# Pair rows and the rest sum: 32x32 block transposes on VectorE in place of flips on TensorE

**Profiler page.** One profiled execution on the slowest core, in us unless ns is written; L12 is line 12 of the kernel. 1 busy time (PEld: TensorE's weight loads), 2 busy tenths in 40 slices (PEclk: granted clock), 3 DMA queues, 4 the chain that ended last, 5 costly groups with the idle time before them and its releaser, 6 DMA issues.

```text
span 620.8 us, 7741 instructions
## 1 busy us (share of the span) xinstructions
PE 600.4 (97%) x2764; PEld 497.5 (80%) x2764; DVE 292.1 (47%) x391; ACT 182.7 (29%) x250; POOL 154.6 (25%) x142
## 2 busy tenths in 40 slices
PE   6999999998988999999899999989999999999998
PEld 6888888887877888888688888778888888888886
DVE  6523131242222332327645256979677774655242
ACT  2533242322222323215332222533232142112214
POOL 5600000032505172005771003830443440000000
PEclk8999999999989999999999999999999999999999
DMA  6702111122213132222244333522333475322210
GB/s 221 262 34 69 34 55 47 35 89 81 89 46 101 34 103 102 101 96 73 82 157 136 101 101 102 162 77 101 102 102 113 141 240 163 102 77 93 101 69 1
DMA packets 23256, 62.01 MB, mean 100 GB/s; under 512 B 8032, under 2 KB 8160, under 8 KB 23232
## 3 DMA queue, kind: packets, MB, share of 16 engines
q1 hardware_dynamic: 12528, 44.66, 21.5%
q0 software_dynamic: 10368, 16.81, 8.9%
q10 hardware_dynamic: 336, 0.23, 0.1%
HBM read 78.43 MB, written 0.00 MB: 126 GB/s over the span
## 4 chain that ended last, share of the span: by engine, by line
PE 82%; issue 7%; POOL 6%; DMA 4%; DVE 1%; ACT 0%; POOLq 0%
PE gemm L614 26%; PE gemm L618 26%; PE gemm L617 26%; POOL rows L238 6%; DMA rows<-tables,pair_index 3%; PE flip L625 2%; DMA rows<-tables,not_index 1%; PE gemm L663 0%; DMA head_i<-head 0%; PE flip L812 0%; PE flip L663 0%; DVE x L464 0%; ACT nt L294 0%; ACT x L306 0%; POOLq L238 0%
## 5 line engine op out<-in xcount | busy, mean ns | idle before, releaser
L448 DVE TENSOR_TENSOR w_lo<-w_raw,w_hi 128x1024 fp32r<-128x1024 f32 x85 | 103.9, 1224 | 274.6 <-ACT w_hi L284 274.1
L614 PE MATMUL gemm<-x,w_hi 128*128 128x512 f32 x552 | 218.7, 396 | 0.9 <-DVE x L464 0.7
L618 PE MATMUL gemm<-x,w_lo 128*128 128x512 f32 x552 | 215.4, 390 | 0.0
L617 PE MATMUL gemm<-x,w_hi 128*128 128x512 f32 x552 | 215.2, 390 | 0.0
L284 ACT ACTIVATE w_hi<-w_raw 128x1024 fp32r<-128x1024 f32 x85 | 90.1, 1060 | 376.7 <-PE gemm L614 373.6
L238 POOL DMA_INDIRECT rows<-tables,pair_index x96 | 108.7, 1132 | 278.4 <-PE flip L625 249.7
L614 PEld LDWEIGHTS gemm<-x,w_hi 128*128 128x128 f32 x552 | 103.8, 188 | 21.8 <-issue 0.9
L618 PEld LDWEIGHTS gemm<-x,w_lo 128*128 128x128 f32 x552 | 103.7, 188 | 21.8
L617 PEld LDWEIGHTS gemm<-x,w_hi 128*128 128x128 f32 x552 | 103.9, 188 | 20.2
L614 PE MATMUL gemm<-hid,w_hi 128*128 128x512 f32 x256 | 102.2, 399 | 0.0
L618 PE MATMUL gemm<-hid,w_lo 128*128 128x512 f32 x256 | 101.1, 395 | 0.0
(11 more groups left out here) (84 smaller groups left out, 236.4 us busy)
## 6 DMA issues: line engine op xcount, KB each, us to landing
w_raw<-weights SPq DMA_DIRECT2D x85, 512.0 KB, 3.2
rows<-tables,pair_index POOLq DMA_INDIRECT x96, 2.8
rows<-tables,rest_index POOLq DMA_INDIRECT x32, 2.4
nt<-dense_t ACTq DMA_DIRECT2D x3, 32.0 KB, 1.8
nt<-w_dense ACTq DMA_DIRECT2D x3, 32.0 KB, 2.0
head_i<-head SPq DMA_DIRECT2D x1, 86.0 KB, 2.1
rows<-tables,not_index POOLq DMA_INDIRECT x4, 6.0
nt<-tables,not_index POOLq DMA_INDIRECT x4, 5.9
```

What stands on the lines that cost most here:

```text
L448: nc.vector.tensor_tensor(w_lo[:, slot, :], w_raw[:, slot, :], w_hi[:, slot, :].bitcast(F32), ALU.subtract).then_inc(w_ready, 1)
L614: first = nc.tensor.matmul(dst, wh, moving[:, 0, k, :], start=start, stop=False)
L617: nc.tensor.matmul(dst, wh, moving[:, 1, k, :], start=False, stop=False)
L618: return nc.tensor.matmul(dst, wl, moving[:, 0, k, :], start=False, stop=stop)
```

**Timings so far.**

| | before |
|---|---|
| time, median of 3 (lowest to highest) | 623.03 us (619.39 to 627.98) |
| span of the profiled execution | 620.8 us |
| TensorE (PE) busy | 600.4 us, 97%, 2764 instructions |
| VectorE (DVE) busy | 292.1 us, 47% |
| ScalarE (ACT) busy | 182.7 us, 29% |
| GpSimd (POOL) busy | 154.6 us, 25% |
| chain that ended last | PE 82%, issue 7%, POOL 6%, DMA 4%, DVE 1% |
| w_raw<-weights loads | 85 of 512 KB |

**Reference program.**

```python
e = stack([tbl_f[ids[:, f]] for f in range(8)], axis=1)          # (512, 8, 1024)
t = tanh(relu(e[:, not_idx] @ Wn1 + bn1) @ Wn2 + bn2)            # two fields
iv = e.at[:, not_idx, :].set(t)
def pair_fuse(pairs, W1, b1, W2, b2):
    v = concatenate([iv[:, pairs[:, 0]], iv[:, pairs[:, 1]]], axis=-1)   # (512, n, 2048)
    return relu(v @ W1 + b1) @ W2 + b2
# and_pairs: two pairs with Wa; or_pairs: one pair with Wo; remaining: 1 for fields in no pair
z = (and_out.sum(1) + or_out.sum(1) + einsum('bfh,f->bh', iv, remaining)) / count
h = relu(concatenate([z, dense_ctx], 1) @ W_top1 + b_top1)       # 1040 -> 512
h = relu(h @ W_top2 + b_top2)                                    # 512 -> 256
y = h @ W_top3
```

**Change tried.** Pair rows are gathered in quarter rows by groups of 32 examples, four quarters of a row on four quadrants of partitions; with the weights' rows put in a matching order on the host, a transposition of each 32x32 block on VectorE (`turn`) gives the tile without TensorE. `turn` writes `nt` 16 to 23 and `convert` splits two tiles at a time. A whole pair element is turned ahead. The rest sum is moved between quadrants by sixteen copies on GpSimd's queue and turned likewise. The `flip` banks join `gemm`, which has eight banks, and the scratch for GpSimd's DMA descriptors is set to 4096. The functions `stage_tile`, `flip_tile`, `quarter_tile`, `flip_next` and `flip_rest` are gone, with their calls.

```diff
-        nt = sb("nt", [P, 18, B])
+        nt = sb("nt", [P, STAGED + KT, B])
...
-        gemm = ctx.enter_context(nc.psum_tensor("gemm", [P, 4, B], F32))
-        flip = ctx.enter_context(nc.psum_tensor("flip", [P, 4, B], F32))
+        gemm = ctx.enter_context(nc.psum_tensor("gemm", [P, 8, B], F32))
...
-            def gather_quarter(slot, element, q, ):
-
-                dst = rows[:, slot, :].rearrange("p (t w) -> p t w", t=BT)
-                for bt in range(BT):
+            def gather_unit(e, u):
+
+                dst = rows[:, u, :].rearrange("p (g w) -> p g w", w=QW)
+                for i in range(PER_UNIT):
+                    g = PER_UNIT * u + i
                     nc.gpsimd.indirect_dma_start(
-                        out=dst[:, bt, :], out_offset=None, in_=row_quarters,
-                        in_offset=bass.IndirectOffsetOnAxis(ap=pair_index[:, element, q, bt:bt + 1], axis=0),
-                        bounds_check=ROWS * QUARTERS - 1, oob_is_err=False).then_inc(rows_in[slot], 16)
+                        out=dst[:, i, :], out_offset=None, in_=row_quarters,
+                        in_offset=bass.IndirectOffsetOnAxis(ap=pair_index[:, e, g:g + 1], axis=0),
+                        bounds_check=ROWS * QUARTERS - 1, oob_is_err=False).then_inc(rows_in[u], 16)
 
             pool.wait_ge(not_index_done, 1)
             for bt in range(BT):
@@ -247,30 +249,28 @@
                 gather_rows(not_rows_1[:, bt, :], not_index[:, 1, bt:bt + 1], not_rows_in)
             pool.wait_ge(index_done, 1)
 
-            for q in range(QUARTERS):
-                for e in range(2):
-
-                    pool.wait_ge(flipped, KT if q == 0 else T_AND_A + 2 * (2 * q - 1) + e + 1)
-                    gather_quarter(e, e, q)
-
-            for stage, t0 in ((1, T_AND_B), (2, T_OR)):
-                for unit in range(8):
-                    q = unit % 4
-                    if unit >= 4:
-                        pool.wait_ge(flipped, t0 + 2 * q + 2)
-                    elif stage == 1:
-                        pool.wait_ge(flipped, T_AND_A + 15 + unit if unit < 2 else KT)
+            for e in range(PAIR_ELEMENTS):
+                for u in range(BT):
+                    if e == 0:
+                        pool.wait_ge(flipped, KT)
                     else:
-                        pool.wait_ge(flipped, T_AND_B + 8 + 2 * q + 2)
-                    gather_quarter(q, 2 * stage + unit // 4, q)
+                        pool.wait_ge(turned, BT * (e - 1) + u + 1)
+                    gather_unit(e, u)
...
+            pool.wait_ge(rest_added, FIELDS * BT)
+            for a in range(P // SQ):
+                for q in range(QUARTERS):
+                    pool.dma_start(rows[SQ * q:SQ * q + SQ, :, QW * a:QW * a + QW],
+                                   rest_rows[SQ * a:SQ * a + SQ, :, QW * q:QW * q + QW]).then_inc(rest_shuffled, 16)
...
-            def pair_tile(t, stage, e, k):
-
-                place = dve.value_load(source_i[0:1, (2 * stage + e) * KT + k:(2 * stage + e) * KT + k + 1],
-                                       min_val=0, max_val=17 * B)
-                src = nt[:].rearrange("p t b -> p (t b)")[:, bass.ds(place, B)]
-                dve.wait_ge(staged, t - T_AND_A + 1)
-                if stage == 0:
-                    dve.wait_ge(activated, G_NOT2 + 2 * k + 2)
+            def turn(e, u):
+
+                dve.wait_ge(rows_in[u], rows_pair(e))
+                dve.wait_ge(x_ready, X_FIRST + HALVES * e)
+                nc.vector.transpose(
+                    out=nt[:, STAGED:, u * P:(u + 1) * P].rearrange("p k (g c) -> p g k c", c=SQ),
+                    in_=rows[:, u, :].rearrange("p (g k c) -> p g k c", g=PER_UNIT, c=SQ)).then_inc(turned, 1)
+
+            def convert(e, j):
+
+                place = dve.value_load(source_i[0:1, e * HALVES + j:e * HALVES + j + 1],
+                                       min_val=0, max_val=(STAGED + KT - 2) * B)
+                src = nt[:].rearrange("p t b -> p (t b)")[:, bass.ds(place, 2 * B)]
+                dve.wait_ge(turned, BT * (e + 1))
+                if e < 2:
+                    dve.wait_ge(activated, G_NOT2 + 4 * j + 4)
                     dve.wait_ge(w_begun, NOT2 + 1)
+                elif e % 2 == 1 and j == HALVES - 1:
+                    dve.wait_ge(summed, G_AND_A + KT * (e // 2))
                 else:
-                    dve.wait_ge(x_used, 16 * (stage - 1) + 8 * e + k + 1)
-                split(src, x[:, e, 0, k, :], x[:, e, 1, k, :], his[0], x_ready)
+                    dve.wait_ge(x_used, (2 * HALVES - 1) * (e // 2 - 1) + HALVES * (e % 2) + j + 1)
+                part = x[:, e % 2, :, 2 * j:2 * j + 2, :].rearrange("p s k b -> p s (k b)")
+                split(src, part[:, 0, :], part[:, 1, :], his[0], x_ready)
                 his[0] += 1
 
+            for u in range(BT):
+                turn(0, u)
             for m in range(KT):
                 weight_lo(NOT2 + m + 2, m % 2)
-                for e in range(2):
-                    pair_tile(T_AND_A + 2 * m + e, 0, e, m)
+                if m % 2 == 1:
+                    convert(0, m // 2)
+            for u in range(BT):
+                turn(1, u)
...
-                add_hidden_out(m, m % 4, G_AND_B + m)
+                add_hidden_out(m, m, G_AND_B + m)
 
             def or_out(m):
                 hidden_out(1, m, G_OR + m)
 
-            def next_tiles(stage, t0):
+            def next_tiles(e):
+
                 def extras(n):
-                    if n >= 12:
-                        for s in range(4 * (n - 12), 4 * (n - 12) + 4):
-                            pair_tile(t0 + s, stage, s // KT, s % KT)
+                    if n < 2:
+                        convert(e + 1, 2 * n)
+                        convert(e + 1, 2 * n + 1)
+                    if n == 8:
+                        for u in range(BT):
+                            turn(e + 2, u)
+                    if n in (13, 14):
+                        convert(e + 2, 2 * (n - 13))
+                        convert(e + 2, 2 * (n - 13) + 1)
+                    if n == 15:
+                        for u in range(BT):
+                            turn(e + 3, u)
                 return extras
...
             def rest_sums(n):
 
+                if n < 2:
+                    convert(5, 2 * n)
+                    convert(5, 2 * n + 1)
+                    return
+                if n < 4:
+                    h = 4 * (n - 2)
+                    first, second = (nt[:, k:k + 4, :].rearrange("p t b -> p (t b)") for k in (h, KT + h))
+                    chained_step(nc.vector.tensor_scalar(first, first, sc[:, 0:1], None, ALU.mult))
+                    chained_step(nc.vector.scalar_tensor_tensor(out=first, in0=second, scalar=sc[:, 1:2], in1=first,
+                                                                op0=ALU.mult, op1=ALU.add))
+                    return
                 if n == 4:
-                    nc.vector.memset(nt[0:DENSE_ROWS, 16:18, :], 0.0).then_inc(dense_clear, 1)
-                if n < 4:
-                    for k in ((), (0, 1, 2), (3, 4, 5), (6, 7))[n]:
-                        chained_step(nc.vector.tensor_scalar(nt[:, k, :], nt[:, k, :], sc[:, 0:1], None, ALU.mult))
-                        chained_step(nc.vector.scalar_tensor_tensor(
-                            out=nt[:, k, :], in0=nt[:, KT + k, :], scalar=sc[:, 1:2], in1=nt[:, k, :],
-                            op0=ALU.mult, op1=ALU.add))
-                    return
-                for r in range(2 * (n - 4), 2 * (n - 4) + 2):
+                    nc.vector.memset(nt[0:DENSE_ROWS, STAGED:STAGED + 2, :], 0.0).then_inc(dense_clear, 1)
+                for r in range(3 * (n - 4), min(3 * (n - 4) + 3, FIELDS * BT)):
                     f, bt = r // BT, r % BT
-                    dve.wait_ge(rows_in[bt], rows_rest(f, bt))
+                    dve.wait_ge(rows_in[bt], rows_rest(f))
                     weight = rest[:, 2, f:f + 1]
                     if f == 0:
                         nc.vector.tensor_scalar(rest_rows[:, bt, :], rows[:, bt, :], weight, None, ALU.mult
@@ -561,17 +579,23 @@
                                                        in1=rest_rows[:, bt, :], op0=ALU.mult, op1=ALU.add
                                                        ).then_inc(rest_added, 1)
 
+            def rest_turn(u):
+                dve.wait_ge(rest_shuffled, 16 * QUARTERS * (P // SQ))
+                nc.vector.transpose(
+                    out=nt[:, STAGED:, u * P:(u + 1) * P].rearrange("p k (g c) -> p g k c", c=SQ),
+                    in_=rows[:, u, :].rearrange("p (g k c) -> p g k c", g=PER_UNIT, c=SQ)).then_inc(rest_turned, 1)
+
             def rest_tile(m):
 
-                dve.wait_ge(flipped, T_REST + m + 1)
-                nc.vector.scalar_tensor_tensor(out=nt[:, m, :], in0=flip[:, m % 4, :], scalar=b_sum[:, m:m + 1],
```

(187 more changed lines are left out.)

79 lines of the change are left out of this document (34 added, 45 removed).

**Estimate beforehand.** The prediction took TensorE to bound the kernel, busy for 600.4 of 620.8 us. From 623 us it took 40 for flips, waits and clock and added 11 for late low parts: 594 us, 582 to 608 in 8 of 10 cases.

**Effect.** New time over old: 0.9668, so faster.

The changed kernel takes 602.38 us (median of 4 executions, 601.84 to 603.88) against 622.38 us for the kernel before on the same chip. The ratio is 0.9668, with a 95% interval of 0.9608 to 0.9728: faster by 3.3%, or 20 us. The forecast was 594 us, with a range of 582 to 608.

A forecast was written before the change was run, and what follows sets the result against it.

The forecast's parts named there:

- the 40 us that it expected to gain: TensorE's stream: removing the flips, their waits for gathers and the NOT2 stretch's clock loss together saves 40 us.
- What the flips cost: TensorE's stream: each of 56 tiles of flips costs 0.45 us, 25 us in all, which goes.
- The waits for gathers and the clock behind them: TensorE: the flips' 11.7 us of waits for gathers go; in NOT2, about 3 us of lost clock come back.
- The transpose on VectorE: VectorE turns 28 units of 128x1024, estimated at 1.2 us each from a subtraction of that size.
- The stage starts: Third chunk's low part from VectorE: 4 us late at AND_A, some 4 us late at OR, just fits at AND_B.
- The shuffles: Sixteen shuffles have some 30 us and should fit at a gather's 1.1 us.
- The charge of 11 us for late low parts and the clock: Stalls at the stage starts, with clock lost after them, add 11 us.

**Why the prediction was right, and where it was not.**

The main cause of the 20 us: TensorE no longer turns pair rows, and no longer waits for their gathers. With those flips and gathers left out of the kernel before, it took 592.8 instead of 624.0 us, 31.2 us less, and 7.3 us more were hidden there by late low parts of the weights and the low clock after them: 38.5 us. About half of it comes back in the changed kernel, because VectorE's new work stands ahead of those low parts in its order: TensorE waits 13.1 us for them and then loses 6.3 us at the low clock, 19.4 us together. With only the order of VectorE's work changed, the kernel took 587.6 us instead of 602.4. The forecast of 594 us was 8 us too low, which is what its 11 us for these late low parts fell short of 19.4; for the 40 us that it expected to gain the runs give some 42.

- **What the flips cost (forecast 25 us at 0.45 us a tile): right.** For 48 tiles the runs give 20.7 us, 0.43 us each: 38.5 us for flips and waits, less the 17.8 us that went when each slot was gathered once. For the 8 tiles of the rest sum that makes about 3.4 us more; this part was not measured alone.
- **The waits for gathers and the clock behind them (forecast 11.7 + 3 us): right mechanism, 3 us too small.** With the gathers done once and every flip kept, the kernel took 606.3 us, 17.8 us less than before. The mis-sized term is mostly the clock: an estimated 4.8 us, from the mean granted clock of 0.987 in 13 executions of the kernel before and 0.9945 in the four with the gathers done once. The 3 us had been read from one profiled execution.
- **The transpose on VectorE (estimated 1.2 us): right.** It took 1.21 us for 128x1024. The Trainium skill, in "VectorE: DVE Perf Modes", section "The three transpose paths", says that VectorE turns separate 32x32 blocks and not a whole 128x128. The changed kernel is built to that, with sixteen copies between quadrants of partitions ahead of the rest sum's turns; no run here left them out.
- **The stage starts (forecast 4 us late at AND_A and at OR, just in time at AND_B): right.** The waits were 3.7 and 2.8 us, and at AND_B's start there was none. For AND_A the forecast's low part was ready near 15 us after the start, though the pieces that it lists come to 11.4 us. The rest is the low part itself, 1.2 us, and the time before the first conversion, which began 2.9 us after the stage (200.2 against 197.3 us); the low part was done 14.7 us after the start.
- **The shuffles (forecast to fit): right.** They took GpSimd 0.56 us each, were issued from 476.4 to 484.8 us and landed at most 8.9 us later; the turn that needs them stood at 504.9 us.
- **The charge of 11 us for late low parts and the clock: this step failed.** It was 19.4 us. The forecast looked for tight spots only at the starts of the stages. In the middle of AND_B the sums of the two AND pairs' hidden layers (5.6 us) and four transposes (4.6 us) stand together ahead of one low part, and TensorE waited 3.0 us. Near the end of OR three additions of the rest sum stand ahead of each low part where there were two, and they wait for gathers that land late: one of the last took 8.2 us from issue to landing, while the DMA engines were busy throughout (share 1.01 from 455 to 468 us); that the full engines made it late is not shown. That is another 3.0 us. And the clock cost 6.3 us after four waits, where some 3 us had been charged for two.

The sum from the runs: 38.5 + 3.4 - 19.4 = 22.5 us to gain; 20.0 us were measured, and the 95% interval of the ratio (0.9608 to 0.9728) makes that 16.9 to 24.4 us. The width comes from the kernel before, which ranges from 619.4 to 628.0 us.

**What to carry to other kernels.**

When work leaves the bounding engine for one with room on average, go through the second engine's queue between every two things that the first one waits for, the middles and ends of stages too: here 10 us of work between two low parts 5.4 us apart cost more than VectorE's whole load of 52% suggests. Put the small piece that is needed soonest ahead of the large piece that is needed later, and put work that waits for a transfer behind it. Then count a wait of the matrix engine with the slow products that may follow it.

**What the runs showed of the hardware that was not expected.**

After TensorE had stood idle for 2.8 to 3.7 us in the changed kernel, the granted clock over the next 3 to 4 us was 0.51 to 0.61, and products started 0.43 us apart instead of 0.227; after waits of 0.9, 1.4 and 1.8 us in the reordered kernel it stayed at 1.00. The Trainium skill, in "TensorE: Matmul & The Clock Gate", section "Wait — 56ns, not 53.3ns?", gives 426.7 ns between the starts of 512-column products at 1.2 GHz and 215.7 ns at 2.4 GHz. The trace agrees at the low level, while at the high one these products are 11 ns further apart.

The length of a wait does not tell alone whether the clock falls. In the kernel before, flips waited for gathers: after waits of 2.4 and 1.9 us the clock over the next 3 us was 0.69 and 0.68, and after others of 1.9, 2.4 and 2.1 us it was 1.00. In the kernel before with only the descriptor scratch set to 4096, it was 0.52 to 0.67 after all five waits of 1.9 to 2.7 us. The executions of the kernel before differ in the same way: the fastest of 13 took 619.3 us at a mean granted clock of 0.994, the slowest 627.4 us at 0.981.

A transpose of 32x32 blocks in fp32 with strided input and output took as long as a plain subtraction of the same size, 1.21 against 1.22 us.
